# FFN results normed straight out of PSUM, and the causal mask added by the array for every diagonal piece of scores

## The chip, the cores and the metric

The kernel runs on one core of one Trainium2 chip. The metric is the device time of one execution in microseconds; the median of several runs is quoted. Engines are named as in the profile: PE is the matmul array, PEld its weight loads, DVE the vector engine, ACT the scalar engine, POOL the engine called GpSimd, SP the engine that issues most transfers. A number such as L1336 is line 1336 of the kernel before.

## The reference

One transformer layer on x of shape (4, 1024, 256), float32, without any affine part in its norms:

```python
x = x + layernorm(attention(layernorm(x)))
x = x + layernorm(ffn(layernorm(x)))

# attention: 16 heads of 16, low-rank q and kv, causal
scores = einsum('bhqd,bhkd->bhqk', q, k) / 4
scores = where(causal, scores, -inf)
ctx = softmax(scores) @ v ; out = ctx @ W_O.T + b_O

# ffn: two Walsh-Hadamard transforms folded into the weights, 1024 hidden units
h = silu(gate(x)) * up(x) ; out = h @ W_down.T
```

## The kernel before

The work is cut into eight halves (b, a): batch b of 4, and a of 2 with 512 tokens each. For each half the array computes the projections ("project", "values"), the scores twice ("sa" for the row maxima, "st" for the probabilities), the products with the values ("pv"), the output projection ("wo") and the FFN ("x2t", "gu", "dn"). No loop order is written out. A planner (class Plan) builds the instruction order of all engines at build time: every step has an estimated duration (function took), a due time from hand-tuned windows (WINDOWS, AT_ENDS), and among the steps that could start within a slack (SLACK) the one due first is taken. Engines run their lists in order, and semaphores carry the dependences. Steps of different halves are thus interleaved: the array fills the time between score pieces with FFN matmuls of the half before.

PSUM has eight banks. Two (psum_V) hold the products with the values; six (psum_X) are handed out by the planner to every other array step. The array waits before it fills a bank until the engine that reads the bank has given it back (psum_taken).

Row maxima. The softmax needs the maximum of each row of scores before the probabilities are computed. For each batch, head h and tile qt of 128 queries, the array computes the scores of 128 queries against the keys up to the diagonal in pieces of at most 512 keys (step "sa", L1330). DVE reduces each piece to one maximum per row (step "row"). A piece that ends on the diagonal must be masked first, and there are two ways:

* joined pieces: the array adds a 128x128 block of 0 and -3e38 to the last 128 keys with one more matmul, whose stationary operand is an identity in bf16 (L1336), and DVE runs a plain maximum (TENSOR_REDUCE, L1097);
* other pieces: DVE runs one custom instruction that adds the mask, writes the sum back to PSUM and keeps the maximum, and reads the maximum out of its accumulator with a second one (L1103).

The function joined decides: all of batch 0 (b < JOINED, which is 1), and in batches 1 to 3 the pieces of up to 256 keys. The diagonal pieces of 384 and 512 keys of batches 1 to 3 go the second way: tiles qt 2, 3, 6 and 7, 16 heads, 3 batches, 192 pieces. Pieces that end before the diagonal (L1100) need no mask.

The end of the FFN. A "dn" step leaves the FFN result of 256 tokens (p is 0 or 1 in each half) in one PSUM bank. ACT copies it to the buffer ffn_raw ("dn copy", L1048), which gives the bank back; DVE computes mean and variance from the copy ("dn sums", L1070 and L1073); POOL takes the root and the shift ("lnf root", four small instructions at L864 to L875); ACT scales and shifts ffn_raw in place ("out norm", L1055, two instructions); POOL adds it to the residual ("add", L942), and SP stores the sum ("out"). There are 16 such chains. There is one ffn_raw, so the copy of a chain waits until the add of the chain before is done.

Of the kernel before, what the change touches and what calls it, by code (L numbers as in the profile page):

```python
# [7 lines left out]
B, N, D = 4, 1024, 256  # L8
# [28 lines left out]
PAIRS = [[(0, 1), (2, 3)], [(0, 1), (2, 3), (4, 5), (6, 7)]]  # L37
KEY_TILES = [[kt for pair in pairs for kt in pair] for pairs in PAIRS]
SLOTS = 3
JOINED = 1  # L40
BANKS = 6
GU_PARTS, DN_PARTS = 4, 8
QUAD_GROUPS = [[(0, 1), (1, 2), (2, QUADS)], [(quad, quad + 1) for quad in range(QUADS)]]
# [4 lines left out]

PERIOD = 205000.0
WINDOWS = {  # L50
    "project": [(-0.463, -0.354), (-0.309, -0.260)],
    "values": [(-0.031, 0.257), (0.031, 0.081)],
    "maxima": [(-0.407, 0.783), (-0.407, 0.783)],
    "scores": [(0.004, 0.274), (0.400, 1.000)],
    "context": [(0.173, 0.576), (0.677, 1.250)],
    "ffn": [(0.402, 0.939), (1.052, 1.430)],
}
SLACK = {"PE": 22.0, "ACT": 256.0, "DVE": 33.0, "Pool": 410.0, "SP": 922.0, "FFN": 60000.0}
TAIL = {"PE": 205.0, "ACT": 140.0, "DVE": 125.0, "Pool": 95.0, "SP": 100.0}
SWITCH = 95.0  # L60
TILES = {"pv": "128x32", "ckv": "128x64", "k": "64x128", "v": "64x128"}
# [2 lines left out]
FOLD_FROM, FOLD_STEP = -0.40, 0.02  # L64
FIRST_LOADS = (-0.80, -0.30)
AT_ENDS = {
    ("context", 0, 0): (0.274, 0.751), ("ffn", 0, 0): (0.280, 1.167), ("project", 0, 0): (0.006, 0.026),
    ("scores", 0, 0): (0.419, 0.485), ("values", 0, 0): (0.577, 0.612), ("context", 0, 1): (0.466, 0.941),
    ("ffn", 0, 1): (1.015, 1.488), ("project", 0, 1): (-0.364, 0.026), ("scores", 0, 1): (0.398, 0.999),
    ("values", 0, 1): (-0.077, 0.000), ("project", 1, 0): (-0.797, -0.488), ("project", 1, 1): (-0.441, -0.397),  # L70
    ("context", 3, 0): (-0.010, 0.137), ("ffn", 3, 0): (0.468, 1.443), ("project", 3, 0): (-0.799, -0.449),
    ("scores", 3, 0): (0.097, 0.304), ("values", 3, 0): (0.097, 0.233), ("context", 3, 1): (0.385, 0.917),
    ("ffn", 3, 1): (0.817, 1.380), ("project", 3, 1): (-0.419, -0.399), ("scores", 3, 1): (0.348, 0.948),
    ("values", 3, 1): (0.216, 0.410),
}

ENGINE = {
    "xt": "PE", "q": "PE", "ckv": "PE", "k": "PE", "v": "PE", "sa": "PE", "mt": "PE", "st": "PE", "pv": "PE",
    "wo": "PE", "x2t": "PE", "gu": "PE", "dn": "PE", "wq": "PE", "wug": "PE", "wd": "PE",
    "xt copy": "ACT", "hi": "ACT", "ckv copy": "ACT", "v copy": "ACT", "exp": "ACT", "x2": "ACT", "x2t copy": "ACT", "tanh": "ACT", "dn copy": "ACT", "out norm": "ACT",  # L80
    "wq copy": "ACT", "max hi": "ACT", "max cast": "ACT", "wug scale": "ACT", "wd scale": "ACT", "minus": "ACT",
    "ln1 sums": "DVE", "ln1 norm": "DVE", "mid": "DVE", "row": "DVE", "join": "DVE", "max rest": "DVE",
    "turn": "DVE", "back": "DVE", "wo add": "DVE", "lna sums": "DVE", "lna add": "DVE", "lnx sums": "DVE", "gate": "DVE",
# [110 lines left out]
def took(op):  # L194

    kind = op[0]
    if kind == "sa":
        heads, on_diagonal = heads_joined(op[1], op[5], op[6]), op[6] + op[7] == (op[5] + 1) * P
        return heads * op[7] / 2.4 + 4 + (heads * P / 2.4 + 10 if joined(op[1], op[5], op[6]) and on_diagonal else 0)
    if kind == "st":  # L200
        return heads_shared(op[2], op[4]) * ((CH * (op[2] + 1) - first_query(op[2], op[4])) / 2.4 + 4)
    if kind == "exp":
        return heads_shared(op[2], op[4]) * (CH * (op[2] + 1) - first_query(op[2], op[4])) / 1.2 + 67
    if kind == "pv":
        return sum((CH * (op[2] + 1) - first_query(op[2], kt)) / 0.6 + 30 for kt in PAIRS[op[2]][op[4]])
    if kind == "row" and joined(op[1], op[5], op[6]):
        return heads_joined(op[1], op[5], op[6]) * op[7] / 0.96 + 70
    if kind == "row":
        return op[7] / 0.96 + (70 if op[6] + op[7] < (op[5] + 1) * P else 167)
    return {  # L210
# [3 lines left out]
        "x2t copy": 495, "tanh": 495, "dn copy": 495, "out norm": 984, "wq copy": 495, "wug scale": 590,  # L214
        "wd scale": 744, "ln1 sums": 1680, "ln1 norm": 1290, "mid": 1060, "join": 176, "max hi": 250, "max rest": 280, "max cast": 250, "max low": 450, "turn": 1250, "back": 660,
        "wo add": 1380, "lna sums": 270, "lna add": 1580, "lnx sums": 1680, "gate": 610, "up": 610, "dn sums": 900,
        "mix": 2300, "signs": 1300, "minus": 250, "low": 1110, "mask": 637, "ln1 root": 1427, "lna root": 1900,
        "lnx root": 1900, "lnf root": 1560, "add": 1200, "wd fold": 1360,
        "x load": 504, "ident load": 504, "uq load": 1008, "kv load": 2520, "h load": 2016, "mask load": 1008, "w load": 504, "g load": 504,
        "d load": 504, "s load": 1008, "o load": 4032,  # L220
        "xr load": 504, "store": 504, "q load": 504, "k load": 504, "k first": 504, "max load": 1512, "out": 504,
    }[kind]
# [26 lines left out]
def bank_given_back(op):  # L249

    kind, rest = op[0], op[1:]
    name = {"xt copy": "xt", "ckv copy": "ckv", "v copy": "v", "row": "sa", "max rest": "mt", "exp": "st",
            "wo add": "wo", "x2t copy": "x2t", "dn copy": "dn",
            "wq copy": "wq", "wug scale": "wug", "wd scale": "wd"}.get(kind)
    if name:
        return (name,) + rest
    if kind == "mid":
        return (WHICH[rest[2]],) + rest[:2] + rest[3:]
    if kind in ("gate", "up"):
        return ("gu",) + rest + (("gate", "up").index(kind),)  # L260
    return None


def follows(op):
# [131 lines left out]
        return [("gate",) + rest, ("gu",) + rest + (GU_PARTS - 1,)] + ([] if first else [("dn",) + before + (TC // 2 - 1, DN_PARTS - 1)])  # L396
    if kind == "dn":
        return [("up", b, a, JT - 1)] + ([("wd fold", FOLDS[1] - 1)] if first else [])
    if kind == "dn copy":
        other = [("add", b, a, rest[2] - 1)] if rest[2] else [] if first else [("add",) + before + (TC // 2 - 1,)]  # L400
        return [("dn",) + rest + (DN_PARTS - 1,)] + other
    if kind == "dn sums":
        return [("dn copy",) + rest]
    if kind == "lnf root":
        return [("dn sums",) + rest]
    if kind == "out norm":
        return [("lnf root",) + rest]
    if kind == "add":
        return [("out norm",) + rest]
    raise KeyError(kind)  # L410
# [16 lines left out]
def chain_after(op):  # L427
# [23 lines left out]
    if kind == "gu":  # L451
        return {1: [("tanh",) + rest[:3], ("gate",) + rest[:3]], 3: [("up",) + rest[:3]]}.get(rest[3], [])
    if kind == "dn":
        names = ("dn copy", "dn sums", "lnf root", "out norm", "add", "out")
        return [(name,) + rest[:3] for name in names] if rest[3] == DN_PARTS - 1 else []
    if kind == "wq":
        return [("wq copy",)]
# [1 line left out]


IN_ORDER = ("exp", "row", "hi", "mid", "low", "tanh", "gate", "up", "mask", "turn", "back", "wo add", "max hi", "max rest", "max cast", "max low", "max load", "out",
            "store", "wug scale", "wd fold", "add", "x2", "dn copy")


class Plan:
# [138 lines left out]
def layer(nc, x, w_dq, w_uq_t, w_dkv_t, w_uk_t, w_uv_t, w_o_t, b_o, su_ug, su_dp, wscale_ug,  # L604
# [8 lines left out]
    with ExitStack() as ctx:  # L613
# [108 lines left out]
        ctx_ready = sem("ctx_ready")  # L722
        x2_ready = sem("x2_ready")
        tanh_ready = sem("tanh_ready")
        ffn_ready = sem("ffn_ready")
        out_ready = sem("out_ready")
        dve_done = sem("dve_done")

# [122 lines left out]
        def _(pool):  # L851
# [26 lines left out]
            for op in plan.program["Pool"]:  # L878
# [58 lines left out]
                    root("lnf", slice(TC * a + 2 * p, TC * a + 2 * p + 2), 4 * n)  # L937
                if kind == "add":
                    b, a, p = rest_
                    pool.wait_ge(ffn_ready, turn[("out norm",) + rest_] + 1)  # L940
                    tiles = xr[:, a, 2 * p:2 * p + 2, :].rearrange("p t d -> p (t d)")
                    nc.gpsimd.tensor_tensor(tiles, tiles, ffn_raw[:].rearrange("p t d -> p (t d)"), ALU.add)\  # L942
                      .then_inc(out_ready, 1)

        @block.scalar
        def _(act):
            for op in plan.program["ACT"]:
# [88 lines left out]
                if kind == "tanh":  # L1036
# [3 lines left out]
                    if n > 1:  # L1040
# [1 line left out]
                        wait_taken(act, "gu", b2, a2, (jt - 2) % JT, 1)  # L1042
                    nc.scalar.activation(tanh_g[:, jt % 2], psum[place(*step)[0]][:], ACT.Tanh, scale=scales_ug[:, JT + jt:JT + jt + 1])\  # L1043
                      .then_inc(tanh_ready, 1)
                if kind == "dn copy":
                    b, a, p = rest_
                    wait_past(act, out_ready, n)
                    nc.scalar.activation(ffn_raw[:].rearrange("p t d -> p (t d)"), src[:], ACT.Copy)\  # L1048
                      .then_inc(psum_taken[bank], 1)
                if kind == "out norm":  # L1050
                    b, a, p = rest_
                    act.wait_ge(rooted["lnf"], 4 * (turn[("lnf root",) + rest_] + 1))
                    for i in range(2):
                        at = slice(TC * a + 2 * p + i, TC * a + 2 * p + i + 1)
                        last = nc.scalar.activation(ffn_raw[:, i], ffn_raw[:, i], ACT.Identity,  # L1055
                                                    bias=shift["lnf"][:, at], scale=rstd["lnf"][:, at])
                    last.then_inc(ffn_ready, 1)

        @block.vector
        def _(dve):  # L1060
# [17 lines left out]
            for op in plan.program["DVE"]:  # L1078
# [141 lines left out]
                      .then_inc(psum_taken[bank], 1)  # L1220
                if kind == "dn sums":
                    b, a, p = rest_
                    wait_taken(dve, "dn", b, a, p)
                    for i in range(2):
                        last = moments("lnf", TC * a + 2 * p + i, ffn_raw[:, i])
                    done = step_done(last)
                    dve.wait_ge(dve_done, done)
                    for i in range(2):
                        last = aggregate("lnf", TC * a + 2 * p + i)
                    last.then_inc(lnf_ready, 1)  # L1230
# [232 lines left out]
```

## Time and profile before

| what | value |
|---|---|
| median of 3 runs | 924.81 us (924.74 to 925.3) |
| profiled execution: its own time | 925.15 us |
| profiled execution: span, first to last instruction | 923.4 us |
| granted PE clock, mean | 0.997 of 2.4 GHz |
| PE / PEld / DVE / ACT / POOL busy | 97% / 49% / 70% / 51% / 25% |

The span is what the profiler saw from the first to the last instruction; the execution's own time is 1.75 us longer. Busy time is the union of an engine's records. A record of a matmul runs from its start to its modelled end, and records of consecutive matmuls overlap, so the distance from start to start is what one costs when they follow each other. In a timeline, "xN" is N like instructions merged in one row: the first start, and the time to the last end.

### The profile page before, as it was taken

Reading aid. Unit: us, or ns where it says so; the run is one execution under the profiler, and the core shown is the slowest. Engines: PE = TensorE matmul, PEld = TensorE weight load, DVE = VectorE, ACT = ScalarE, POOL = GpSimd, SP = SyncE. Lnnn points to the kernel's source line nnn. Section 1 sums busy time; section 2 is a strip of 40 time slices with the busy share of each in tenths; the row PEclk is TensorE's granted clock in tenths of the full one; section 3 lists DMA queues with packets and bytes.
Section 4 is the critical chain, followed back from the end, with each engine's and each line's share of the span. In section 5 each row is a group of like instructions: output and inputs, shape, how many; then the busy total and the mean of one; then the engine's idle time right before and its main releaser. Section 6 shows DMA issues by size and latency. Waiting matters only on the chain.

```text
span 923.4 us, 13756 instructions
## 1 busy us (share of the span) xinstructions
PE 892.0 (97%) x4856; PEld 451.7 (49%) x4856; DVE 646.8 (70%) x1488; ACT 466.8 (51%) x923; POOL 231.1 (25%) x379
## 2 busy tenths in 40 slices
PE   5999999999999999999999999999999999999996
PEld 3444444445554654446544474445544465334745
DVE  4469997688867767687798685667887666662431
ACT  2345655564555165555664427564664537656221
POOL 3634332101332132232242122210231122111302
PEclk9999999999999999999999999999999999999998
DMA  8995214011210002672134101340220001000000
GB/s 239 326 277 182 59 52 138 18 35 55 63 35 1 1 25 73 196 232 77 33 101 149 35 13 35 105 136 2 65 86 2 2 1 47 1 2 1 12 11 23
DMA packets 72698, 68.05 MB, mean 74 GB/s; under 512 B 9011, under 2 KB 72115, under 8 KB 72627
## 3 DMA queue, kind: packets, MB, share of 16 engines
q1 hardware_dynamic: 72086, 66.65, 23.4%
q8 instruction: 39, 0.64, 0.3%
q10 hardware_dynamic: 544, 0.52, 0.2%
q14 instruction: 29, 0.24, 0.1%
HBM read 37.40 MB, written 29.36 MB: 72 GB/s over the span
## 4 chain that ended last, share of the span: by engine, by line
PE 89%; DVE 4%; ACT 2%; issue 2%; DMA 1%; SPq 1%; POOL 1%; POOLq 0%; DVEq 0%; ACTq 0%
PE psum_X L1413 24%; PE psum_V L1380 14%; PE psum_X L1330 13%; PE psum_X L1360 12%; PE psum_X L1427 12%; PE psum_X L1393 3%; PE psum_X L1285 3%; DVE row_max L1097 2%; PE psum_X L1336 2%; PE psum_X L1253 2%; ACT probs L1021 1%; DMA wug<-w_up_t 1%; PE psum_X L1301 1%; PE psum_X L1263 1%; PE psum_X L1288 1%
## 5 line engine op out<-in xcount | busy, mean ns | idle before, releaser
L1021 ACT ACTIVATE probs<-psum_X 128x512 f32<-128x512 f32 (+1 forms) x608 | 315.7, 576 | 207.7 <-PE psum_X L1360 197.8
L1413 PE MATMUL psum_X<-late,wug 128*128 128x512 f32 x512 | 249.4, 597 | 2.1 <-ACT late L1035 1.2
L1330 PE MATMUL psum_X<-k_stack,q_stack 96*128 96x512 bf16 (+3 forms) x768 | 208.4, 327 | 2.2 <-ACT probs L1021 1.2
L1360 PE MATMUL psum_X<-q_stack,k_stack 99*128 99x512 bf16 (+3 forms) x768 | 202.5, 326 | 1.6 <-ACT probs L1021 0.8
L1097 DVE TENSOR_REDUCE row_max<-psum_X 128x1 f32<-128x512 f32 (+3 forms) x224 | 137.6, 661 | 31.7 <-PE psum_X L1336 28.0
L927 POOL TENSOR_SCALAR_AFFINE_SELECT probs<-probs 128x512 f32<-128x512 f32 x128 | 83.2, 654 | 278.8 <-ACT probs L1021 278.6
L1100 DVE TENSOR_REDUCE row_max<-psum_X 128x1 f32<-128x512 f32 x192 | 125.4, 681 | 36.9 <-PE psum_X L1330 36.4
L1380 PE MATMUL psum_V<-probs,v_ones 128*32 128x512 f32 (+3 forms) x1536 | 143.8, 492 | 2.4 <-POOL probs L927 1.1
L1103 DVE CUSTOM_DVE_ANT_0 psum_X<-psum_X,mask 128x384 f32<-128x384 f32 (+1 forms) x192 | 116.0, 645 | 31.9 <-PE psum_X L1330 31.0
L1413 PEld LDWEIGHTS psum_X<-late,wug 128*128 128x128 f32 x512 | 92.6, 190 | 71.2 <-issue 54.3
L1427 PE MATMUL psum_X<-wd,hT 128*128 128x256 f32 x512 | 126.2, 380 | 0.9 <-DVE hT L1219 0.9
L1360 PEld LDWEIGHTS psum_X<-q_stack,k_stack 99*128 99x128 bf16 x768 | 68.9, 97 | 106.0 <-issue 55.2
L1330 PEld LDWEIGHTS psum_X<-k_stack,q_stack 96*128 96x128 bf16 x768 | 69.1, 97 | 102.2 <-issue 55.8
L1427 PEld LDWEIGHTS psum_X<-wd,hT 128*128 128x128 f32 x512 | 95.6, 189 | 22.1 <-issue 2.6
L1043 ACT ACTIVATE late<-psum_X,scales_ug 128x512 f32<-128x512 f32 x64 | 44.0, 687 | 83.6 <-PE psum_X L1413 82.8
L1211 DVE SCALAR_TENSOR_TENSOR late<-late,psum_X 128x512 f32<-128x512 f32 x64 | 43.6, 681 | 59.1 <-ACT late L1043 59.1
L1380 PEld LDWEIGHTS psum_V<-probs,v_ones 128*32 128x32 f32 x1536 | 41.0, 109 | 88.1 <-issue 72.4
L1219 DVE TENSOR_TENSOR hT<-late,psum_X 128x512 f32<-128x512 f32 x64 | 43.9, 686 | 26.0 <-PE psum_X L1413 25.5
L915 POOL TENSOR_TENSOR parts<-rest,parts 128x512 bf16<-128x512 f32 x32 | 37.2, 1162 | 57.2 <-DVE parts L1148 57.2
L920 POOL TENSOR_TENSOR max_parts<-max_rest,max_parts 16x128 bf16<-16x128 f32 x32 | 14.3, 446 | 147.8 <-ACT max_parts L1012 147.8
L1336 PE MATMUL psum_X<-mask,ident 128*128 128x256 bf16 (+2 forms) x160 | 43.7, 273 | 0.0
L1145 DVE TENSOR_TENSOR rest<-psum_X,parts 128x512 f32<-128x512 f32 x32 | 21.8, 682 | 16.5 <-ACT parts L985 16.5
(92 smaller groups left out, 668.5 us busy)
## 6 DMA issues: line engine op xcount, KB each, us to landing
k_stack<-k_scratch SPq DMA_DIRECT2D x30, 384.0 KB, 4.4
q_stack<-q_scratch SPq DMA_DIRECT2D x24, 384.0 KB, 4.7
q_scratch<-parts SPq DMA_DIRECT2D x16, 384.0 KB, 3.1
k_scratch<-parts SPq DMA_DIRECT2D x16, 384.0 KB, 3.0
xr<-x SPq DMA_DIRECT2D x8, 512.0 KB, 3.8
q_scratch<-parts SPq DMA_DIRECT2D x16, 256.0 KB, 3.1
k_scratch<-parts SPq DMA_DIRECT2D x16, 256.0 KB, 3.2
out<-xr SPq DMA_DIRECT2D x16, 256.0 KB, 2.1
```

The source lines that it names most:

```text
L927: nc.gpsimd.affine_select(out=tile, in_=tile, compare_op=ALU.is_ge, fill=0.0, base=0, pattern=[[0, QUAD], [1, P]], channel_multiplier=-1). ...
L1021: nc.scalar.activation(probs[:, slot, h:h + heads, columns], scores, ACT.Exp, scale=DH ** -0.5)\
L1043: nc.scalar.activation(tanh_g[:, jt % 2], psum[place(*step)[0]][:], ACT.Tanh, scale=scales_ug[:, JT + jt:JT + jt + 1])\
L1097: nc.vector.tensor_reduce(of[:, i % 2, columns], src[:, 0:heads * keys].rearrange("p (h n) -> p h n", h=heads), AX_X, ALU.max).then_inc(ps ...
L1100: nc.vector.tensor_reduce(row_max0[:, i % 2, column:column + 1], src[:, 0:keys], AX_X, ALU.max)\
L1103: nc.vector.tensor_tensor_reduce(src[:, 0:keys], src[:, 0:keys], mask[:, CH - keys:CH], 1.0, MASKED, ALU.add, ALU.max, row_max[:, i % 2, c ...
L1330: last = nc.tensor.matmul(dst[:, keys * i:keys * (i + 1)], q_stack[0:KS, a, head + i, P * qt - CH * a:P * (qt + 1) - CH * a], k_stack[0:KS ...
L1336: last = nc.tensor.matmul(diagonal, ident16[:], mask[:, CH - P:CH].unsqueeze(1).broadcast_to((P, heads, P)), start=False, stop=True, skip_ ...
L1360: last = nc.tensor.matmul(dst[:, width * i:width * (i + 1)], k_stack[0:KM, head + i, P * kt:P * (kt + 1)], q_stack[0:KM, a, head + i, colu ...
L1380: last = nc.tensor.matmul(psum[bank][32 * h:32 * (h + 1), columns], v_ones[:, home_of_values(b, kt), col:col + 32], probs[:, slot, h, colu ...
L1413: last = nc.tensor.matmul(psum[bank][:], wug[:, c, j0:j0 + P], x2T[:, c, :], start=(c == 0), stop=(c == DT - 1))
L1427: last = nc.tensor.matmul(psum[bank][:, D * i:D * (i + 1)], hT[:, jt, P * t:P * (t + 1)], wd[:, jt, :], start=(jt == 0), stop=(jt == JT - 1))
```

## The change

JOINED goes from 1 to 4, so joined is true for every piece: the 192 diagonal pieces of 384 and 512 keys in batches 1 to 3 get the extra matmul on the array, and DVE runs TENSOR_REDUCE on them; the custom instruction is no longer issued. The step "dn copy" is gone: DVE takes the moments out of the PSUM bank, ACT's "out norm" reads the bank and writes ffn_raw, and gives the bank back; POOL's add waits for that. The wait for the add of the chain before moves from the copy to "out norm". The planner's windows, the slack of DVE and the due times at both ends are other numbers, so the order of all engines is planned anew.

```diff
-JOINED = 1
+JOINED = 4
 WINDOWS = {
-    "project": [(-0.463, -0.354), (-0.309, -0.260)],
-    "values": [(-0.031, 0.257), (0.031, 0.081)],
+    "project": [(-0.453, -0.344), (-0.408, -0.359)],
+    "values": [(-0.080, 0.197), (0.029, 0.069)],
     "maxima": [(-0.407, 0.783), (-0.407, 0.783)],
-    "scores": [(0.004, 0.274), (0.400, 1.000)],
-    "context": [(0.173, 0.576), (0.677, 1.250)],
+    "scores": [(-0.016, 0.274), (0.400, 1.000)],
+    "context": [(0.173, 0.508), (0.522, 1.095)],
     "ffn": [(0.402, 0.939), (1.052, 1.430)],
 }
-SLACK = {"PE": 22.0, "ACT": 256.0, "DVE": 33.0, ...
+SLACK = {"PE": 22.0, "ACT": 256.0, "DVE": 41.0, ...
...
-    ("context", 0, 0): (0.274, 0.751), ("ffn", 0, 0): (0.280, 1.167), ...
+    ("context", 0, 0): (0.274, 0.748), ("ffn", 0, 0): (0.412, 1.177), ...
...
 # ACT
-                if kind == "dn copy":
+                if kind == "out norm":
                     b, a, p = rest_
                     wait_past(act, out_ready, n)
-                    nc.scalar.activation(ffn_raw[:].rearrange("p t d -> p (t d)"), src[:], ACT.Copy)\
-                      .then_inc(psum_taken[bank], 1)
-                if kind == "out norm":
-                    b, a, p = rest_
                     act.wait_ge(rooted["lnf"], 4 * (turn[("lnf root",) + rest_] + 1))
                     for i in range(2):
                         at = slice(TC * a + 2 * p + i, TC * a + 2 * p + i + 1)
-                        last = nc.scalar.activation(ffn_raw[:, i], ffn_raw[:, i], ACT.Identity,
+                        last = nc.scalar.activation(ffn_raw[:, i], src[:, D * i:D * (i + 1)], ACT.Identity,
                                                     bias=shift["lnf"][:, at], scale=rstd["lnf"][:, at])
-                    last.then_inc(ffn_ready, 1)
+                    last.then_inc(psum_taken[bank], 1)
 # DVE
                 if kind == "dn sums":
                     b, a, p = rest_
-                    wait_taken(dve, "dn", b, a, p)
+                    wait_filled(dve, "dn", b, a, p)
                     for i in range(2):
-                        last = moments("lnf", TC * a + 2 * p + i, ffn_raw[:, i])
+                        last = moments("lnf", TC * a + 2 * p + i, psum[place("dn", b, a, p)[0]][:, D * i:D * (i + 1)])
 # POOL
                 if kind == "add":
-                    pool.wait_ge(ffn_ready, turn[("out norm",) + rest_] + 1)
+                    wait_taken(pool, "dn", b, a, p)
```

## Rows read from the trace of the kernel before

**Rows 1.** The page: span, and busy time of each engine.

```profile
span 923.4 us, 13756 instructions
...
PE 892.0 (97%) x4856; PEld 451.7 (49%) x4856; DVE 646.8 (70%) x1488; ACT 466.8 (51%) x923; POOL 231.1 (25%) x379
```

**Rows 2.** Windows: length, then busy us and count of each engine.

```profile
0.00:160.00 160.00, 143.00 (x809) 68.43 (x810) 123.61 (x269) 77.31 (x156) 62.64 (x87) 1.00 0.60 184
160.00:860.00 700.00, 695.85 (x3864) 349.25 (x3863) 504.68 (x1176) 374.42 (x741) 155.87 (x266) 1.00 0.17 54
```

**Rows 3.** PE's timeline near 302 us: start, us, instruction.

```profile
302.15 0.39 PE L1360 MATMUL psum_X<-q_stack,k_stack 99*128 99x128 bf16 x4
302.38 0.38 PE L1330 MATMUL psum_X<-k_stack,q_stack 96*128 96x512 bf16 x1
302.60 1.02 PE L1413 MATMUL psum_X<-late,wug 128*128 128x512 f32 x2
303.45 0.38 PE L1330 MATMUL psum_X<-k_stack,q_stack 96*128 96x512 bf16 x1
```

**Rows 4.** PE's timeline near 62 us, batch 0: masked pieces of 384 keys.

```profile
62.03 0.33 PE L1330 MATMUL psum_X<-k_stack,q_stack 96*128 96x384 bf16 x1
62.20 0.22 PE L1336 MATMUL psum_X<-mask,ident 128*128 128x128 bf16 x1
62.26 0.33 PE L1330 MATMUL psum_X<-k_stack,q_stack 96*128 96x384 bf16 x1
```

**Rows 5.** PE's timeline near 182 us: a mask ahead of FFN matmuls.

```profile
182.08 0.22 PE L1336 MATMUL psum_X<-mask,ident 128*128 128x128 bf16 x1
182.14 1.07 PE L1413 MATMUL psum_X<-late,wug 128*128 128x512 f32 x2
```

**Rows 6.** DVE's groups by shape: busy us, mean ns, idle before.

```profile
L1103 DVE CUSTOM_DVE_ANT_0 psum_X<-psum_X,mask 128x512 f32<-128x512 f32 x96 | 65.0, 712 | 13.6 <-PE psum_X L1330 13.2
...
L1103 DVE CUSTOM_DVE_ANT_0 psum_X<-psum_X,mask 128x384 f32<-128x384 f32 x96 | 51.6, 578 | 18.3 <-PE psum_X L1330 17.8
...
L1097 DVE TENSOR_REDUCE row_max<-psum_X 128x4 f32<-128x512 f32 x32 | 21.7, 677 | 3.9 <-PE psum_X L1336 3.9
```

**Rows 7.** DVE's timeline near 432 us: masked pieces one after another.

```profile
432.33 0.73 DVE L1103 CUSTOM_DVE_ANT_0 psum_X<-psum_X,mask 128x512 f32<-128x512 f32 x1
432.98 0.14 DVE L1103 DVE_READ_ACCUMULATOR2_ANT row_max<- 128x1 f32 x1
432.98 0.73 DVE L1103 CUSTOM_DVE_ANT_0 psum_X<-psum_X,mask 128x512 f32<-128x512 f32 x1
```

**Rows 8.** DVE's timeline near 207 us: three plain maxima of 512.

```profile
206.89 1.87 DVE L1097 TENSOR_REDUCE row_max<-psum_X 128x4 f32<-128x512 f32 x3
```

**Rows 9.** Waits of PEld, 160 to 872 us: total, times, longest us.

```profile
PEld psum_X L1360 <- ACT probs L1021: 9.5, 35, 0.4
PEld psum_X L1330 <- ACT probs L1021: 6.7, 22, 0.5
...
PEld psum_X L1360 <- DVE row_max L1100: 1.7, 7, 0.3
...
PEld psum_X L1330 <- DVE row_max L1103: 1.6, 5, 0.4
...
PEld psum_V L1380 <- DVE row_max L1103: 0.8, 1, 0.8
...
PEld psum_X L1330 <- DVE row_max L1097: 0.5, 2, 0.2
```

**Rows 10.** ACT's timeline near 430 us: one chain behind "dn".

```profile
429.10 0.60 ACT L1048 ACTIVATE ffn_raw<-psum_X 128x512 f32<-128x512 f32 x1 [0.27 <-PE psum_X L1427]
...
433.17 1.10 ACT L1055 ACTIVATE ffn_raw<-ffn_raw,shift_lnf,rstd_lnf 128x256 f32<-128x256 f32 x2
```

**Rows 11.** Chain that ended last, 850 us to the end.

```profile
900.96 14.06 PE psum_X L1427 x64
915.03 0.02 issue
915.05 0.61 ACT ffn_raw L1048
915.66 0.02 issue
915.68 0.76 DVE stats_lnf L1070 x2
```

More of the change, by code:

```diff
@@ L50 @@
 WINDOWS = {
-    "project": [(-0.463, -0.354), (-0.309, -0.260)],
-    "values": [(-0.031, 0.257), (0.031, 0.081)],
+    "project": [(-0.453, -0.344), (-0.408, -0.359)],
+    "values": [(-0.080, 0.197), (0.029, 0.069)],
     "maxima": [(-0.407, 0.783), (-0.407, 0.783)],
-    "scores": [(0.004, 0.274), (0.400, 1.000)],
-    "context": [(0.173, 0.576), (0.677, 1.250)],
+    "scores": [(-0.016, 0.274), (0.400, 1.000)],
+    "context": [(0.173, 0.508), (0.522, 1.095)],
     "ffn": [(0.402, 0.939), (1.052, 1.430)],
 }
-SLACK = {"PE": 22.0, "ACT": 256.0, "DVE": 33.0, "Pool": 410.0, "SP": 922.0, "FFN": 60000.0}
+SLACK = {"PE": 22.0, "ACT": 256.0, "DVE": 41.0, "Pool": 410.0, "SP": 922.0, "FFN": 60000.0}
 TAIL = {"PE": 205.0, "ACT": 140.0, "DVE": 125.0, "Pool": 95.0, "SP": 100.0}
@@ L66 @@
 AT_ENDS = {
[L67 to L73, printed above, removed]
+    ("context", 0, 0): (0.274, 0.748), ("ffn", 0, 0): (0.412, 1.177), ("project", 0, 0): (0.010, 0.030),
+    ("scores", 0, 0): (0.419, 0.485), ("values", 0, 0): (0.983, 1.038), ("context", 0, 1): (0.466, 0.941),
+    ("ffn", 0, 1): (0.897, 1.488), ("project", 0, 1): (-0.364, 0.026), ("scores", 0, 1): (0.398, 0.999),
+    ("values", 0, 1): (0.134, 0.211), ("project", 1, 0): (-0.797, -0.488), ("project", 1, 1): (-0.441, -0.397),
+    ("context", 3, 0): (-0.010, 0.137), ("ffn", 3, 0): (0.468, 1.443), ("project", 3, 0): (-0.755, -0.405),
+    ("scores", 3, 0): (0.097, 0.289), ("values", 3, 0): (0.193, 0.329), ("context", 3, 1): (0.385, 1.036),
+    ("ffn", 3, 1): (0.817, 1.393), ("project", 3, 1): (-0.338, -0.318), ("scores", 3, 1): (0.348, 0.948),
     ("values", 3, 1): (0.216, 0.410),
@@ L79 @@
     "wo": "PE", "x2t": "PE", "gu": "PE", "dn": "PE", "wq": "PE", "wug": "PE", "wd": "PE",
-    "xt copy": "ACT", "hi": "ACT", "ckv copy": "ACT", "v copy": "ACT", "exp": "ACT", "x2": "ACT", "x2t copy": "ACT", "tanh": "ACT", "dn copy": "ACT", "out norm": "ACT",
+    "xt copy": "ACT", "hi": "ACT", "ckv copy": "ACT", "v copy": "ACT", "exp": "ACT", "x2": "ACT", "x2t copy": "ACT", "tanh": "ACT", "out norm": "ACT",
     "wq copy": "ACT", "max hi": "ACT", "max cast": "ACT", "wug scale": "ACT", "wd scale": "ACT", "minus": "ACT",
@@ L213, in took @@
         "xt copy": 495, "hi": 495, "ckv copy": 280, "v copy": 495, "x2": 984,
-        "x2t copy": 495, "tanh": 495, "dn copy": 495, "out norm": 984, "wq copy": 495, "wug scale": 590,
+        "x2t copy": 495, "tanh": 495, "out norm": 984, "wq copy": 495, "wug scale": 590,
         "wd scale": 744, "ln1 sums": 1680, "ln1 norm": 1290, "mid": 1060, "join": 176, "max hi": 250, "max rest": 280, "max cast": 250, "max low": 450, "turn": 1250, "back": 660,
@@ L252, in bank_given_back @@
     name = {"xt copy": "xt", "ckv copy": "ckv", "v copy": "v", "row": "sa", "max rest": "mt", "exp": "st",
-            "wo add": "wo", "x2t copy": "x2t", "dn copy": "dn",
+            "wo add": "wo", "x2t copy": "x2t", "out norm": "dn",
             "wq copy": "wq", "wug scale": "wug", "wd scale": "wd"}.get(kind)
@@ L398, in follows @@
         return [("up", b, a, JT - 1)] + ([("wd fold", FOLDS[1] - 1)] if first else [])
-    if kind == "dn copy":
-        other = [("add", b, a, rest[2] - 1)] if rest[2] else [] if first else [("add",) + before + (TC // 2 - 1,)]
-        return [("dn",) + rest + (DN_PARTS - 1,)] + other
     if kind == "dn sums":
-        return [("dn copy",) + rest]
+        return [("dn",) + rest + (DN_PARTS - 1,)]
     if kind == "lnf root":
@@ L406, in follows @@
     if kind == "out norm":
-        return [("lnf root",) + rest]
+        other = [("add", b, a, rest[2] - 1)] if rest[2] else [] if first else [("add",) + before + (TC // 2 - 1,)]
+        return [("lnf root",) + rest] + other
     if kind == "add":
@@ L453, in chain_after @@
     if kind == "dn":
-        names = ("dn copy", "dn sums", "lnf root", "out norm", "add", "out")
+        names = ("dn sums", "lnf root", "out norm", "add", "out")
         return [(name,) + rest[:3] for name in names] if rest[3] == DN_PARTS - 1 else []
@@ L461 @@
 IN_ORDER = ("exp", "row", "hi", "mid", "low", "tanh", "gate", "up", "mask", "turn", "back", "wo add", "max hi", "max rest", "max cast", "max low", "max load", "out",
-            "store", "wug scale", "wd fold", "add", "x2", "dn copy")
+            "store", "wug scale", "wd fold", "add", "x2", "out norm")
 class Plan:
@@ L724, in layer @@
         tanh_ready = sem("tanh_ready")
-        ffn_ready = sem("ffn_ready")
         out_ready = sem("out_ready")
@@ L1044, in _ @@
                       .then_inc(tanh_ready, 1)
-                if kind == "dn copy":
+                if kind == "out norm":
                     b, a, p = rest_
                     wait_past(act, out_ready, n)
-                    nc.scalar.activation(ffn_raw[:].rearrange("p t d -> p (t d)"), src[:], ACT.Copy)\
-                      .then_inc(psum_taken[bank], 1)
-                if kind == "out norm":
-                    b, a, p = rest_
                     act.wait_ge(rooted["lnf"], 4 * (turn[("lnf root",) + rest_] + 1))
```

## The prediction

> **What bounds the kernel now.** I read the page first. PE is busy 97% of the span and no other engine is above 70% [rows 1]. That alone proves little, because records of matmuls overlap: a piece of 512 keys is recorded with 0.38 us, yet the next matmul starts 0.22 us after it [rows 3]. A gap of up to 0.16 us behind such a piece would still be counted as busy. So the second view is the timeline of PE in the middle of the run, read from start to start. At 302 us four score matmuls of 128 columns take 0.23 us, a piece of 512 keys 0.22, two FFN records 0.85, and 302.15 to 303.45 is used up without a rest [rows 3]. PE is really full there, and the order around it does not matter: what is added to PE is added to the time, unless a gap takes it up.
>
> Third view, how much gap there is. The windows show 700 us from 160 to 860 in which PE is idle for 4.15 us, while DVE is busy 505 of the 700 and ACT 374 [rows 2]. From 0 to 160 us PE is idle for 17 us [rows 2], but that stretch is batch 0, where every piece is joined already. Gaps too short to show are bounded by the waits of PE's weight loads between 160 and 872 us: 8 rows of waits for DVE's row maxima (L1097, L1100, L1103), 1.7 us the longest and 0.5 the last, sum up to 8.2 us; 3 of them, 3.2 us, are for the custom maxima at L1103; the two largest for ACT's exponentials are 9.5 and 6.7 us [rows 9]. These are upper bounds, since a weight load can wait beside a matmul that still streams.
>
> **The change part by part.**
>
> *The mask matmuls.* 192 pieces (96 of 512 keys, 96 of 384 [rows 6]) get one matmul of 128 columns in bf16. Batch 0 shows the same pair of instructions: a piece of 384 keys starts at 62.03, its mask at 62.20, the next piece at 62.26 [rows 4], so the mask holds PE for 0.06 us. Does the weight load of an FFN matmul, a float32 one, fit behind so short a matmul? At 182 us a mask is followed by FFN matmuls, again 0.06 us later [rows 5]. Four scores of 128 columns in 0.23 us give the finer figure 0.0575 [rows 3]. I take 0.058 us: 192 x 0.058 = 11.1 us, with bounds 11.0 (0.0575) and 11.5 (0.06). The cover that could hide it would be idle PE, and the 4.15 us above is all that shows.
>
> The Trainium skill ("TensorE: Matmul & The Clock Gate", section "Back-to-back issue gap") gives about 81 ns for a sustained stream of pairs of weight load and matmul with 128 columns. By it the masks would cost 192 x 0.081 = 15.6 us (an estimate from that page). The rows above, for this very instruction, show 0.06 us, so the trace does not agree and I leave its figure out of the sum.
>
> *DVE's side of the masks.* A custom maximum of 512 is recorded with 0.712 us, and a second instruction of 0.14 follows [rows 6, 7], which looks like 0.85 us against 0.68 for a plain maximum. But from start to start it is 432.33 to 432.98, 0.65 us: the second instruction lies beside the next one [rows 7]. Three plain maxima of 512 end within 1.87 us, the last recorded with 0.677 [rows 6, 8], so one costs (1.87 - 0.68) / 2 = 0.60. DVE thus gains some 0.05 us on each of 192, about 10 us in all (for 384 keys I assume the same), and it is not the engine that is full. In time this is worth only what PE's waits for DVE give back. A piece's bank comes free sooner (0.68 against 0.85 us after DVE starts, less the 0.06 of the mask). Between nothing and the whole 8.2 us of waits for row maxima, I take 2.0 us, nearer to nothing, because the three rows of L1103 hold 3.2 us and these waits partly lie beside a running matmul.
>
> *The copy that goes.* 15 of the 16 chains behind "dn" have FFN and score work of other halves beside them, or, for the first of the last two, the second's matmuls; ACT, which gives back 0.6 us each time, is busy half the span [rows 1]. They are worth nothing on PE's path. The last chain is on the path to the end: matmuls end, 915.05 the copy starts, 915.68 DVE's moments start [rows 11]. The 0.63 us between go; the moments then read PSUM in place of the buffer. No row shows them so, but a plain maximum over 512 elements of PSUM is 0.677 us [rows 6], and two moments over 256 each take 0.76 together [rows 11], so I expect no visible loss. Gain 0.6 us, bounds 0 and 0.7.
>
> *The bank that is held.* Today a "dn" bank is given back when the copy ends, 0.6 us after the matmuls. Now it stays until "out norm" has read it. In the chain at 430 us the copy starts at 429.10 and the two norms end at 433.17 + 1.10 = 434.27 [rows 10]; without the copy's 0.6 us that is a hold of 4.6 us. 16 chains times 4 us more are 64 us of one bank, of six banks over 700 us. Behind a bank that is missing stands PE, and all its later steps. The lower bound is nothing; the upper is one stall of 0.5 us for each chain, the longest of the two ACT waits [rows 9]: 8 us. I take 0.3, since 64 of 4200 bank-us is 1.5%. The wait for the add of the chain before moves later in its chain, so it can only bind less. ACT's "out norm" waited for POOL's root before as well, and the same exponentials are queued behind it.
>
> *The new windows.* They move due times of all steps, so the order is another one. They add no work and no transfer; what they do to gaps cannot be read from this trace. Its bounds are within the rivals.
>
> Sum, against the profiled execution's own time (0.34 us above the median): 925.15 + 11.1 - 2.0 - 0.6 + 0.3 = 933.95. Against the median: 924.81 + 8.8 = **933.6 us**. From the bounds, with all 8.2 us of waits given back, 924.8 + 11.0 - 0.7 - 8.2 = 926.9; with nothing given back and 2 us for held banks, 924.8 + 11.5 + 2 = 938.3.
>
> **The rivals.**
>
> *The new order closes PE's gaps (faster).* With DVE quicker by 10 us the planner may place pieces, exponentials and FFN matmuls so that PE hardly waits. To be faster by 0.2%, 1.85 us (about what a measurement of this kernel can tell from no change), more than 11.1 - 0.6 + 1.85 = 12.4 us of gaps have to go. For it: the row-maxima and exponential waits together are 8.2 + 16.2 = 24.4 us; if two thirds of that go, 924.8 + 11.1 - 0.6 - 16 = 919 us. Against it: idle PE in the same 700 us is 4.15 us, and ACT's load hardly changes. Chance 0.11.
>
> *The masks fall into free array time (faster).* If the array had room, the masks would cost nothing and only the gains stay: 924.8 - 2.0 - 0.6 = 922.2. For it, PEld is busy only 49% [rows 1]; against it, the starts at 302 us leave no room [rows 3]. Chance 0.03. The Trainium skill ("Trainium Kernel Development and Optimization", section "Performance Expectations") says that the matmul row is a bad measure of how close a kernel is to its limit and that the share of weight loads is a good one; by that rule this rival would be the likely one. The trace disagrees here: start to start PE is full.
>
> *It comes out even.* Gaps of 8.7 to 12.4 us go, for instance all waits for row maxima and some for ACT: about 925 us. Chance 0.10.
>
> *Held banks or dearer masks.* If each of the 16 chains stalls PE for 0.5 us and nothing is given back: 924.8 + 11.1 + 8 - 0.6 = 943; with half of that 939. Chance 0.06.
>
> **How the numbers follow.** The likeliest case, PE pays for the masks and little comes back, has 0.70, and by itself 927 to 938 us. Faster: 0.11 + 0.03 = 0.14. Within 0.2%: 0.10. Slower: 0.70 + 0.06 = 0.76. For the range I leave out the faster cases below 924 (about 0.13) and the dearer ones above 938 (0.05): 924 to 938 us.
>
> **What the profile after should show.** L1336's successor has 352 records in place of 160, 192 more, and PE's busy time over the span is still 97%; a mask is followed 0.06 us later by the next matmul, in batches 1 to 3 too. The custom maxima are gone, DVE's share falls by about one point, and its records by 192. ACT has 16 fewer instructions, and in the last chain moments start within 0.05 us of the last matmul. PE's idle time between 160 and 860 us is still a few us. The prediction is wrong if the span grows by less than 5 us: then waits of PEld for DVE or ACT must have fallen by as much as is missing, or the first 160 us have become shorter; if those waits are unchanged and the span did not grow, my price of a mask is wrong.

## The result, and the profile after

| | before | after |
|---|---|---|
| median, us | 925.05 (924.74 to 925.47, 4 runs) | 936.44 (936.40 to 938.01, 4 runs) |
| ratio | | 1.0121, 95% interval 1.0109 to 1.0134 |
| span of the profiled execution, us | 923.4 | 936.3 |

The kernel after is slower by 11.4 us. The forecast was 933.6, slower by 8.8, with a range of 924 to 938. The profiled execution of after took 938.01 us and the other three 936.40 to 936.44: its mean granted clock is 0.995 where theirs is 0.998 (0.94 in its first 30 us, where before has 1.00), so its span holds some 1.6 us that the median does not.

The page after: span and busy time of each engine, to be held against [rows 1].

```profile
span 936.3 us, 13933 instructions
...
PE 905.7 (97%) x5048; PEld 462.8 (49%) x5048; DVE 640.0 (68%) x1296; ACT 457.1 (49%) x907; POOL 230.2 (25%) x379
```

PE has 5048 - 4856 = 192 matmuls more and the same 97%; DVE has 192 instructions less and its share falls by two points, ACT has 16 less. The windows of after, columns as in [rows 2]:

```profile
160.00:860.00 700.00, 696.11 (x3990) 351.89 (x3992) 490.68 (x967) 365.93 (x728) 152.76 (x263) 1.00 0.18 54
```

PE is idle for 3.9 us of the 700, against 4.15 before [rows 2]. DVE is busy 14 us less in that stretch, and PE's idle time hardly changed. PE's timeline of after near 287 us, a masked piece in batch 1:

```profile
286.28 0.33 PE L1323 MATMUL psum_X<-k_stack,q_stack 96*128 96x384 bf16 x1
286.45 0.22 PE L1329 MATMUL psum_X<-mask,ident 128*128 128x128 bf16 x1
286.51 1.07 PE L1406 MATMUL psum_X<-late,wug 128*128 128x512 f32 x2
287.42 0.38 PE L1353 MATMUL psum_X<-q_stack,k_stack 99*128 99x512 bf16 x1
```

The mask starts 0.17 us behind its piece and the FFN matmul 0.06 behind the mask, as in batch 0 before [rows 4, 5]: nothing around it gives way. The waits of PE's weight loads for DVE's row maxima, 160 to 872 us (total, times, longest):

```profile
PEld psum_X L1323 <- DVE row_max L1090: 4.6, 17, 0.5
...
PEld psum_X L1353 <- DVE row_max L1090: 4.4, 17, 0.5
...
PEld psum_V L1373 <- DVE row_max L1090: 1.0, 2, 0.8
```

That is 10.0 us. Before had 9.0: the eight rows that the prediction added up hold 8.2, and three more of 0.2 and 0.3 us were left out there. The last chain after "dn", from the chain that ended last, beside [rows 11]:

```profile
914.44 14.07 PE psum_X L1420 x64
928.50 0.02 issue
928.53 0.77 DVE stats_lnf L1063 x2
```

The moments start 0.03 us after the last matmul, where it was 0.65 with the copy between, and two moments out of PSUM take 0.77 us against 0.76 out of the buffer. A bank that is held, in the timelines of PE, then ACT, near 437 us:

```profile
436.13 0.81 PE L1420 MATMUL psum_X<-wd,hT 128*128 128x256 f32 x3
```

```profile
440.16 1.02 ACT L1048 ACTIVATE ffn_raw<-psum_X,shift_lnf,rstd_lnf 128x256 f32<-128x256 f32 x2
```

From 436.94 to 441.18 it is 4.2 us; 4.6 were expected from [rows 10].

### The profile page after: what moved, and what is told of

It is laid out like the page before. It is cut to its first block, busy times and chain, and to the rows that moved or that the text cites. A ratio compares the mean times of both kernels' runs of the same rounds, so it can differ in the third digit from the quotient of the medians.

```text
span 936.3 us, 13933 instructions
## 1 busy us (share of the span) xinstructions
PE 905.7 (97%) x5048; PEld 462.8 (49%) x5048; DVE 640.0 (68%) x1296; ACT 457.1 (49%) x907; POOL 230.2 (25%) x379
## 4 chain that ended last, share of the span: by engine, by line
PE 89%; DVE 4%; ACT 2%; DMA 1%; issue 1%; SPq 1%; POOL 1%; POOLq 0%; DVEq 0%; ACTq 0%
PE psum_X L1406 24%; PE psum_V L1373 14%; PE psum_X L1323 13%; PE psum_X L1353 12%; PE psum_X L1420 12%; PE psum_X L1386 3%; PE psum_X L1329 3%; PE psum_X L1278 2%; DVE row_max L1090 2%; PE psum_X L1246 2%; DMA wug<-w_up_t 1%; PE psum_X L1294 1%; ACT probs L1018 1%; PE psum_X L1256 1%; DVE xr L1188 1%
## 5 line engine op out<-in xcount | busy, mean ns | idle before, releaser
L1090 DVE TENSOR_REDUCE row_max<-psum_X 128x1 f32<-128x512 f32 (+3 forms) x608 | 370.6, 653 | 108.2 <-PE psum_X L1329 66.6
L1323 PE MATMUL psum_X<-k_stack,q_stack 96*128 96x512 bf16 (+3 forms) x768 | 211.1, 327 | 2.5 <-ACT probs L1018 1.6
L1353 PE MATMUL psum_X<-q_stack,k_stack 99*128 99x512 bf16 (+3 forms) x768 | 199.8, 326 | 1.4 <-ACT probs L1018 0.8
L1353 PEld LDWEIGHTS psum_X<-q_stack,k_stack 99*128 99x128 bf16 x768 | 67.0, 97 | 97.7 <-issue 51.4
L1420 PEld LDWEIGHTS psum_X<-wd,hT 128*128 128x128 f32 x512 | 94.2, 190 | 19.7 <-issue 2.3
L1329 PE MATMUL psum_X<-mask,ident 128*128 128x128 bf16 (+2 forms) x352 | 85.9, 244 | 0.0
L1329 PEld LDWEIGHTS psum_X<-mask,ident 128*128 128x128 bf16 x352 | 34.4, 98 | 19.8 <-issue 7.9
L1048 ACT ACTIVATE ffn_raw<-psum_X,shift_lnf,rstd_lnf 128x256 f32<-128x256 f32 x32 | 16.3, 559 | 40.8 <-POOL shift_lnf L872 40.7
```

Source lines behind the costliest of these rows:

```text
L1090: nc.vector.tensor_reduce(of[:, i % 2, columns], src[:, 0:heads * keys].rearrange("p (h n) -> p h n", h=heads), AX_X, ALU.max).then_inc(ps ...
L1323: last = nc.tensor.matmul(dst[:, keys * i:keys * (i + 1)], q_stack[0:KS, a, head + i, P * qt - CH * a:P * (qt + 1) - CH * a], k_stack[0:KS ...
L1329: last = nc.tensor.matmul(diagonal, ident16[:], mask[:, CH - P:CH].unsqueeze(1).broadcast_to((P, heads, P)), start=False, stop=True, skip_ ...
L1353: last = nc.tensor.matmul(dst[:, width * i:width * (i + 1)], k_stack[0:KM, head + i, P * kt:P * (kt + 1)], q_stack[0:KM, a, head + i, colu ...
L1420: last = nc.tensor.matmul(psum[bank][:, D * i:D * (i + 1)], hT[:, jt, P * t:P * (t + 1)], wd[:, jt, :], start=(jt == 0), stop=(jt == JT - 1))
```

## The experiments

Four theories were kept. A: the array is full, and the masks cost what they stream. B: the loss comes from FFN banks held longer. C: DVE's relief gives something back. D: each order that the planner makes has gaps of its own, and a new one costs some us whatever the change is. The first question was to separate the instructions from the order: in the runs named "same order" the planner keeps the estimates of before, so that the lists of all engines stay those of before, and only what is emitted at a step differs.

| run | us | before, beside it | ratio (95%) |
|---|---|---|---|
| e1, masks, same order | 935.81 | 925.47 | 1.0112 (1.0099 to 1.0126) |
| e2, masks, planned anew | 943.50 | 925.47 | 1.0189 (1.0175 to 1.0203) |
| e3, plain maxima without masks, same order | 925.27 | 925.47 | 0.9997 (0.9988 to 1.0006) |
| e4, masks twice, same order | 944.59 | 925.47 | 1.0203 (1.0187 to 1.0219) |
| e5, norms alone, planned anew | 935.19 | 925.49 | 1.0099 (1.0084 to 1.0113) |
| e6, after's order, masks back on DVE | 929.94 | 925.49 | 1.0052 (1.0040 to 1.0065) |
| e7, batch 0's masks on DVE, same order | 927.08 | 925.49 | 1.0013 (1.0004 to 1.0023) |
| e8, norms in the last half, same order | 924.85 | 925.49 | 0.9994 (0.9986 to 1.0003) |
| e9, all masks of batches 1 to 3 on DVE, same order | 924.73 | 925.29 | 0.9996 (0.9987 to 1.0004) |
| e10, new windows alone | 927.47 | 925.29 | 1.0028 (1.0018 to 1.0039) |
| e11, order for held banks | 932.34 | 925.29 | 1.0067 (1.0054 to 1.0080) |
| e12, one estimate changed | 933.23 | 925.29 | 1.0086 (1.0073 to 1.0099) |

**The masks in the order of before (e1, e3, e4).** e1:

```diff
-JOINED = 1
+JOINED = 4
...
+def planned(b, qt, k0):
...
+    return b < 1 or keys_from(qt, k0) <= CH // 2
...
 # took(), the planner's estimates; "sa" in the same way
-    if kind == "row" and joined(op[1], op[5], op[6]):
+    if kind == "row" and planned(op[1], op[5], op[6]):
```

> The kernel before, in its own order of instructions on every engine, with the 192 mask matmuls added and plain maxima on DVE for those pieces; FFN end as before. Theory A (the array is full, each mask costs it 0.058 us): 925 + 11.1 = 936 us, within 1.5. Theory B (the masks mostly fit into gaps, and the loss comes from the new windows and the held banks): under 929. Theory C (DVE's relief gives part back): 928 to 934.

e3 is e1 without the new matmuls:

```diff
-                    masks = joined(b, qt, k0) and k0 + keys == (qt + 1) * P
+                    masks = planned(b, qt, k0) and k0 + keys == (qt + 1) * P
```

> As the first, but the 192 mask matmuls are left out, so those 192 pieces are not masked before their maximum; DVE alone is relieved, in the order of before. Theory A: DVE was not what the array waited for, 924 to 925.5 us, no measurable change. Theory C: 917 to 923, up to 8.2 us of waits for row maxima given back.

e4 is e1 with one more matmul for each new mask:

```diff
+                        again = not planned(b, qt, k0)
+                        if again:
+                            nc.tensor.matmul(diagonal, ident16[:], mask[:, 0:P]...,
+                                             start=False, stop=False, skip_group_check=True)
                         last = nc.tensor.matmul(diagonal, ident16[:], mask[:, CH - P:CH]...
```

> As the first, with a second matmul of the same shape, which adds zeros, ahead of each of the 192 masks. Theory A: twice the price, 925 + 22.2 = 947 us, within 2. Theory B: the first mask fills what gap there is, so the second costs more than the first one did: the step from one to two is larger by 4 us or more than the step from none to one.

e1 and e3 differ by the 192 matmuls alone: 935.81 - 925.27 = 10.5 us, 0.055 us each. That is theory A's price, measured in the order of before, and nearly the whole result. e3 against before is DVE's relief alone: no measurable change, so theory C is down in this order. PE's windows of e3 agree:

```profile
160.00:860.00 700.00, 695.63 (x3863) 348.80 (x3862) 496.54 (x985) 373.91 (x741) 154.89 (x265) 1.00 0.18 54
```

DVE is busy 8 us less than before in this stretch [rows 2], near the 10 that its starts gave, and PE's idle time stays above 4 us. The waits of PE's weight loads for row maxima, 160 to 872 us, hardly fell either, 7.9 us in place of 9.0; the three largest rows of e3:

```profile
PEld psum_X L1365 <- DVE row_max L1102: 3.1, 13, 0.3
PEld psum_X L1335 <- DVE row_max L1102: 2.6, 11, 0.4
PEld psum_V L1385 <- DVE row_max L1102: 1.5, 2, 0.8
```

The second mask cost 944.59 - 935.81 = 8.8 us, less than the first, so the guess behind theory B's line, that gaps had taken up part of the first one, has no support. e4 missed the 947 of theory A by 2.4 us; why the second mask is cheaper stays open.

**The same masks with a new order (e2).** JOINED = 4 in the kernel before and nothing else.

> The kernel before with JOINED = 4 alone: old windows, FFN end as before, but the planner knows the masks and makes its own order. Theory A: 936, within 2, like the same masks in the old order. Theory B: an order fit for the masks wins back several us against the old order, under 932. If it is above 940, the old windows do not suit the masks and the new windows of the change are worth the difference.

943.50, that is 7.7 us above e1, with the same instructions (about 6 where both have a mean granted clock of 0.998: 941.85 and 935.71). The planner, told of the masks, made a worse order. This was the first sign that orders differ by more than half of the whole change.

**The norms (e5, e8).** e5 is the kernel after with JOINED = 1 and the windows of before.

> The kernel before with the FFN norms out of PSUM alone: masks and windows as before, the planner makes its own order. Theory A (only the last chain's copy is on the path): 924.4 us if the old windows suit the new steps. Theory B (held banks stall the array): 927 to 933. Theory D (each new order of the planner costs or gives several us by itself, as the replanned masks did, which came out 7.7 us above the same masks in the old order): anywhere from 924 to 932, and then the trace shows more idle or switching on the array, not around the banks of the FFN results.

e8 keeps the order of before and reads the norms out of PSUM in the last half only:

```diff
+                last_half = rest_[:2] == (B - 1, NCH - 1)
+                if kind == "dn copy" and last_half:
+                    continue
...
-                        last = nc.scalar.activation(ffn_raw[:, i], ffn_raw[:, i], ...
+                        last = nc.scalar.activation(ffn_raw[:, i], src[:, D * i:D * (i + 1)] if last_half else ffn_raw[:, i], ...
```

> The kernel before in its own order, with the copy left out and the norms read from PSUM in the two chains of the last half only. Theory A: 0.6 us off the end, 924.8 us beside 925.4 for before in the same call, and moments start within 0.05 us of the last matmul. If the reads from PSUM are slower than those from the buffer: no gain.

e8's medians differ by 0.6 us, as expected, but the interval holds 1; the trace shows the step itself. In e8's chain the moments follow the matmuls within 0.03 us:

```profile
901.28 14.07 PE psum_X L1438 x64
915.34 0.02 issue
915.37 0.77 DVE stats_lnf L1080 x2
```

e5 lost 9.7 us, more than any of its theories named. All 16 norms out of PSUM in the order of before were not tried: with the banks held longer, engines that follow that order could wait for each other in a circle (reasoned, not run). So B and D were told apart from the other side.

**Order or held banks (e11, e12, e10).** In e11 the planner believes that a "dn" bank comes back with the norm, while the chip still gives it back with the copy:

```diff
-            "wo add": "wo", "x2t copy": "x2t", "dn copy": "dn",
+            "wo add": "wo", "x2t copy": "x2t", "out norm": "dn",
...
 # ACT
-                back = bank_given_back(op)
+                back = {"dn copy": ("dn",) + rest_, "out norm": None}.get(kind, bank_given_back(op))
```

> The kernel before, instructions and waits unchanged, but the planner believes that the bank of an FFN result comes back only with the norm, so it makes an order for held banks, while on the chip the copy gives it back early. Norms alone came out at 935 us. Theory B (banks that are really held stall the array): near 925 here. Theory D (the order made for held banks is the poorer one, whoever holds them): 930 to 936 here.

e12 changes one estimate of the planner, `"out norm": 984` to `1100`:

> The kernel before with one number of the planner changed, the estimate for the norm step (984 to 1100 ns); no instruction, wait or bank rule differs, only the order. Theory D: a chance change of the order costs some us, 927 to 933. If orders are alike: 925 within 1 us, and then the loss of the norms alone is theirs and not that of any new order.

e10 is the kernel before with WINDOWS, SLACK and AT_ENDS of after:

> The kernel before with the windows, due times and DVE slack of the change alone; masks, copies and all instructions as before. Theory D (each order has its own several us of gaps, and windows suit only the steps they were made for): 928 to 935 us. If the new windows are better for any set of steps: under 924.

e11 came to 932.34 with no bank held longer, and e12 to 933.23 with no change to any step at all. e10 lost 2.2 us, just less than its expectation named. Windows of e12, the whole stretch and four short ones:

```profile
160.00:860.00 700.00, 693.29 (x3831) 343.51 (x3830) 498.64 (x1164) 374.73 (x741) 153.89 (x264) 1.00 0.18 54
...
480.00:484.00 4.00, 2.64 (x11) 0.82 (x11) 3.93 (x11) 3.29 (x8) 2.04 (x5) 0.95 0.03 8
484.00:488.00 4.00, 3.99 (x25) 2.09 (x25) 3.97 (x11) 2.22 (x5) 1.90 (x2) 0.63 0.16 57
...
698.00:702.00 4.00, 2.69 (x19) 0.93 (x18) 3.97 (x16) 2.52 (x7) 2.44 (x6) 1.00 0.01 3
702.00:706.00 4.00, 4.00 (x23) 1.58 (x24) 2.38 (x7) 2.00 (x5) 1.05 (x2) 0.57 0.00 0
```

PE is idle for 6.7 us in place of 4.15, and has placed 33 matmuls fewer by 860 us than before [rows 2]. Theory D holds: in these runs windows and steps that were not made for each other cost 2 to 8 us, and every new order lost. Gaps are not all of it. Twice in e12 (near 484 and 702 us) the granted clock, the seventh column, falls right behind a stretch with gaps; from the clock, each fall took about 1.7 us of the array (an estimate), so some 3.4 of the 7.9 us. All four executions of e12 have a mean granted clock of 0.993 or 0.994. e11 agrees: its three executions at 0.996 took 932.3 to 932.4, the one at 0.998 took 930.3. e5 is 2.85 us above e11, but its profiled execution has a fall in the first 40 us (0.96) that e11's has not (1.00). So a little over 1 us is left for banks really held, and it is not clean, since e5's order lacks the copies.

**The order of after (e6).** The kernel after, planned as if the masks were there, with JOINED = 1 where instructions are emitted.

> The kernel after in its own order, with the 192 mask matmuls taken out again and the custom maxima back on DVE; norms out of PSUM and new windows stay. Theory A: the masks are worth 10.5 us here as well, so 936.4 - 10.5 = 926 us; what is left against before, 0 to 1.5 us, is the norms and the new order together. If DVE's relief matters in this order: 928 or more.

929.94, above the 928 that was named as the sign that DVE's relief matters in this order. From e6 to after the masks, with DVE's relief, cost 6.5 us; the same pair in the order of before (before to e1) is 10.3. If the 192 matmuls cost 10.5 us here too, which no run shows, the plain maxima give back about 4 us in this order (an estimate). Its windows, and its two largest rows of PE's weight loads waiting for row maxima, 160 to 872 us (L1101 is the custom maximum in e6):

```profile
160.00:860.00 700.00, 694.47 (x3837) 342.43 (x3836) 502.07 (x1165) 368.07 (x730) 153.74 (x264) 1.00 0.18 54
```

```profile
PEld psum_X L1328 <- DVE row_max L1101: 5.7, 17, 0.5
PEld psum_X L1358 <- DVE row_max L1101: 4.0, 13, 0.4
```

PE is idle for 5.5 us against 3.9 in after, and all waits for row maxima hold 19.7 us against 10.0: with the custom maxima back, the array waits for DVE in an order that was made for the plain ones. Parts of the change are thus not to be added across orders.

**Work taken off the array (e7, e9).** If the array is full, less work on it should be faster. e7 has JOINED = 0, in the order of before:

> The kernel before in its own order, with the 64 masks of 384 and 512 keys in batch 0 taken off the array too and the custom maxima in their place. Price of a mask in a stretch where the array is full: 64 x 0.055 = 3.5 us, so 921.9 us if the array is what binds in batch 0. If DVE binds there (it is busy 98% from 80 to 120 us), its 64 x 0.05 = 3.2 us more take the place: 924 to 926.

e9 takes the other masks of batches 1 to 3 off:

```diff
-                    masks = joined(b, qt, k0) and k0 + keys == (qt + 1) * P
+                    masks = b == 0 and k0 + keys == (qt + 1) * P
...
+                    if b and heads > 1:
+                        for i2 in range(heads):
+                            piece, at = src[:, keys * i2:keys * (i2 + 1)], column + TC * i2
+                            last = nc.vector.tensor_tensor_reduce(piece, piece, mask[:, CH - keys:CH], 1.0, MASKED,
+                                                                  ALU.add, ALU.max, row_max[:, i % 2, at:at + 1])
+                        last.then_inc(psum_taken[bank], 1)
```

> The kernel before in its own order, with the other masks of batches 1 to 3 (those of the pieces of 128 and 256 keys, 24 matmuls of 512 columns and 48 of 256) taken off the array as well: DVE runs its custom maximum once for each head of such a piece. The array loses 24 x 0.22 + 48 x 0.112 = 10.7 us of matmuls, DVE gains some 15 us (an estimate from its rows of 384 and 512 keys). Theory A (the array is full, DVE has room in batches 1 to 3): 914 to 917 us, faster than both kernels. If DVE's longer hold of those banks stalls the array: 920 or more.

Neither was faster. e7 is 1.6 us slower than before, outside both of its expectations, and its trace shows that the granted clock has a part in it. One window, in e7 and then in before:

```profile
42.00:46.00 4.00, 3.91 (x15) 2.73 (x16) 3.23 (x10) 1.41 (x4) 0.93 (x1) 0.50 1.07 289
```

```profile
42.00:46.00 4.00, 3.84 (x20) 2.30 (x20) 3.97 (x9) 1.65 (x4) 1.53 (x2) 1.00 1.09 298
```

Eleven of e7's twelve executions have a mean granted clock of 0.993 to 0.996 and took 925.9 to 929.2 us; the one at 0.997 took 924.67, like before. So the loss comes with the fallen clock, and in the one execution without it the 3.5 us of matmuls still bring nothing.

e9, with 10.7 us less on the array (the estimate of its expectation) and more work on DVE, is no faster. Its windows, and its waits of PE's weight loads between 160 and 860 us:

```profile
160.00:860.00 700.00, 691.73 (x3795) 340.91 (x3794) 519.82 (x1490) 374.08 (x741) 155.63 (x268) 1.00 0.17 54
```

```profile
PEld psum_X L1336 <- DVE row_max L1098: 6.9, 17, 0.7
PEld psum_X L1366 <- DVE row_max L1098: 4.1, 10, 0.9
PEld psum_X L1366 <- DVE row_max L1106: 4.1, 13, 0.4
PEld psum_X L1366 <- DVE row_max L1109: 3.4, 7, 0.8
PEld psum_X L1336 <- DVE row_max L1106: 3.2, 8, 0.5
```

DVE is busy 15 us more, as estimated, and PE is idle for 8.3 us in place of 4.15; these five rows of waits for row maxima alone hold 21.7 us, where all of before's hold 9.0. The matmuls went, and waits for DVE came in their place. No run takes matmuls off the kernel before without loading DVE. No version was found that is faster than the kernel before by more than the measurement can tell.

## Why the prediction was right

*The mask matmuls*, 11.1 us, measured 10.5 (e1 against e3). Reading PE from start to start, and taking the price from the same instruction in batch 0, was the step that carried the forecast. The figure of about 81 ns in the Trainium skill ("TensorE: Matmul & The Clock Gate", section "Back-to-back issue gap") would have made it 15.6 us (an estimate from that page); the runs do not agree, with 55 ns for each mask.

*The rival that the masks fall into free array time* is refuted by the same pair. The Trainium skill ("Trainium Kernel Development and Optimization", section "Performance Expectations") names the share of weight loads, beside a second figure that was not worked out here, as a good measure of the distance to the limit. The trace does not agree: PEld is busy 49% before and after, and matmuls that were priced at 11.1 us cost 10.5.

*DVE's relief*, put at 2.0 us, was the term that was mis-sized, and its size depends on the order. In the order of before e3 measured 0.2 us, with an interval that holds nothing: the work on DVE fell as reckoned (8 us less busy), but PE's waits for row maxima hardly did. In the order of after it is about 4 us, by the estimate from e6.

*The copy that goes*, 0.6 us: the chain of after shows 0.62 less between the last matmul and the moments; e8's time agrees but cannot prove it.

*Held banks* (0.3 us) *and the new order* (no term). By the runs in the order of before, 11.4 - 10.3 + 0.6 = 1.7 us are left for both. By e6, the masks with DVE's relief are 6.5 us, and the norms with the new order 4.5 (929.94 against 925.49). The two accounts are no contradiction, since the parts do not add across orders; held banks and order were not separated. The prediction said that the order's effect on gaps could not be read from the trace and gave it no size; e12 shows that it has one, 7.9 us for a change of a single estimate, falls of the clock included. By the account of e6 the forecast put the masks with DVE's relief 2.6 us too high (11.1 - 2.0 against 6.5) and the rest 4.8 too low. That the sum came out so near is therefore in part luck. The new windows may have helped, since the masks with the old windows, planned anew, stood at 943.5, but no run has the whole change with the old windows. The new windows are no gain by themselves (e10, 2.2 us slower).

*The sentence that what is added to PE is added to the time* holds in the order of before. From e1 to e3 as much comes off PE and off the time, with DVE unchanged. It does not follow that work moved from PE to DVE is saved: e9 took about as much off PE as the change put on, loaded DVE with 15 us, and gained nothing. In the kernel before, PE is full with DVE just keeping up.

## What to carry to other kernels

Judge a full engine from start to start, and price an added instruction by the same instruction elsewhere in the trace; a relief of another engine is worth nothing until an experiment without the added cost shows it, and what it is worth in one order need not hold in another. Where a planner makes the order, measure a change in the old order first, and then one meaningless change of an estimate: here that alone moved the time by 7.9 us, more than most parts of the change. Look at the granted clock of each stretch before a loss is put down to an engine. That an engine is full does not mean that moving its work elsewhere pays: see whether the engine that takes it over has the time.

## What the runs showed of the hardware

In e5 PE's clock fell after a stretch with gaps. Windows of e5, columns as in [rows 2], then PE's timeline:

```profile
556.00:560.00 4.00, 3.23 (x14) 1.36 (x11) 3.93 (x15) 2.35 (x5) 2.86 (x7) 1.00 0.69 241
560.00:564.00 4.00, 3.25 (x7) 1.41 (x8) 2.36 (x5) 3.39 (x8) 3.44 (x5) 0.68 0.28 98
```

```profile
559.14 0.39 PE L1353 MATMUL psum_X<-q_stack,k_stack 99*128 99x512 bf16 x1
560.19 0.39 PE L1323 MATMUL psum_X<-k_stack,q_stack 96*128 96x256 bf16 x2 [0.66 <-DVE rest L1138]
560.42 0.27 PE L1329 MATMUL psum_X<-mask,ident 128*128 128x256 bf16 x1
561.25 3.64 PE L1278 MATMUL psum_X<-xT,wq 128*128 128x512 f32 x4 [0.56 <-DVE row_max L1093]
```

PE idled for 0.66 and 0.56 us between short matmuls, and the four records that followed took 3.64 us. At full clock two float32 records of this size take 0.85 us [rows 3], so four take about 1.9 with the last one's end (an estimate). The granted clock of that window is 0.68, a mean over the levels of 2.4 and 1.2 GHz. So the fall cost some 1.7 us here. e12's two falls also came right behind stretches with gaps: PE was busy 2.64 and 2.69 us of the two windows of 4 us in which the gaps lie (rows above). That the gaps make the clock fall is read from this succession and not shown; no run changes one without the other. It was not expected in a kernel whose PE is 97% busy, and it is part of what a poor order costs.
